# Transposing attention probabilities: from TensorE to VectorE blocks and SBUF-to-SBUF transfers

## The diff under test

- Probabilities are scaled on ScalarE (`share`), in place of VectorE.
- VectorE transposes each 32x32 block of a unit's probabilities in one instruction (`turn`) and writes them into `blocks`. The three off-diagonal block rows of each of four source partition groups are moved to their partitions by twelve transfers on the SyncE queue for every two units, the four diagonal ones by GpSimd copies.
- `weigh` reads the moved blocks through a strided view, in which the queries stand in another order; `keep` restores the order. It runs two groups behind.
- The output projection is summed pair by pair in PSUM (`put_out`), in banks that were used by the transposes, opened by a product with zeros; the ring of ten kept results becomes two buffers.
- Projections of keys and values come at other places in the group.

```diff
@@ -1175,7 +1173,7 @@
     dk, HD, HP = 64, 1024, 8
...
     U = G * TB
-    OR = 10
+    QB, KB = 4, 16
     NK, kT = early.NK, early.keys
@@ -1200,39 +1198,61 @@
         vs = [early.v[:], c.xn[:].rearrange("p (t j) d -> p t (j d)", t=TB)]
...
         p = c.sb(ctx, tag + "probs", [P, 3, 2, S], F32)
-        pT = c.sb(ctx, tag + "probs_T", [P, 2, 2, TB, S], F32)
-        oT = c.sb(ctx, tag + "o_T", [P, OR, S], F32)
+        blocks = c.sb(ctx, tag + "probs_blocks", [P, 2, KB, 128], F32)
+        pT = c.sb(ctx, tag + "probs_T", [P, 2, TB, 2, QB, 128], F32)
+        oT = c.sb(ctx, tag + "o_T", [P, 2, S], F32)
+        zero = c.sb(ctx, tag + "zero", [P, 1], BF16)
         ob = c.sb(ctx, tag + "out_biased", [P, TB, D], F32)
...
         s = c.ps(ctx, tag + "scores", [P, 2, 2, 512], F32)
-        tp = c.ps(ctx, tag + "probs_tp", [P, 2, TB, P], F32)
+        out = c.ps(ctx, tag + "out_acc", [P, TB, D], F32)
         op = c.ps(ctx, tag + "o_acc", [P, 512], F32)
         aux = c.ps(ctx, tag + "aux", [P, 512], F32)
-        (q_done, q_ready, k_done, k_ready, v_done, v_ready, s_done, m_done, e_done, rd_done, sc_done, turned, copied, w_done,
+        (q_done, q_ready, k_done, k_ready, v_done, v_ready, s_done, m_done, e_done, rd_done, sc_done, turned, stayed, w_done,
          oT_copied, out_done, out_read, x_ready, ln_asked, ln_done, rstd_done, x_renewed, chain) = (
-            c.sem(tag + n) for n in ("q_done q_ready k_done k_ready v_done v_ready s_done m_done e_done rd_done sc_done p_turned p_copied "
+            c.sem(tag + n) for n in ("q_done q_ready k_done k_ready v_done v_ready s_done m_done e_done rd_done sc_done p_turned p_stayed "
                                      "w_done oT_copied out_done out_read x_ready ln_asked ln_done rstd_done x_renewed "
...
 
-        def values_at(g, t):
-            b, r = divmod(g, HP)
-            slots = ((1, 1), (2, 1), (4, 1), (4, 2), (5, 1), (6, 1), (7, 1), (7, 2))
-            return (b + 1) * 8 + slots.index((r, t)) if b + 1 < B and (r, t) in slots else None
+        moved = [[c.sem(f"{tag}p_moved{i}{half}") for half in range(2)] for i in range(2)]
+        zero_set = c.sem(tag + "zero_set")
+        MOVES = QB * (QB - 1)
+        def value_at(g):
+            return HP + g - 2 if g >= 2 and HP + g - 2 < B * HP else None
+        def key_at(g):
+            return g + 2 if NK <= g + 2 < G else None
 
...
         def wait_values(eng, j):
-            wait_pos(eng, v_ready, j - 8)
-        def out_at(g, t):
-            b, r = divmod(g, HP)
-            slots = ((1, 2), (2, 2), (3, 1), (3, 2))
-            return (b - 1) * TB + slots.index((r, t)) if b >= 1 and (r, t) in slots else None
+            wait_pos(eng, v_ready, j - HP)
+        def wait_moved(eng, k):
+            g, half = divmod(k, 2)
+            eng.wait_ge(moved[g % 2][half], 16 * MOVES * (g // 2 + 1))
+            eng.wait_ge(stayed, QB * (k + 1))
+        def block_rows(i, k, kb):
+            return blocks[QB * 8 * i:QB * 8 * (i + 1), k % 2, kb::QB, :]
+        def turned_rows(i, k, kb):
+            g, half = divmod(k, 2)
+            return pT[QB * 8 * kb:QB * 8 * (kb + 1), g % 2, :, half, i, :]
+        def wait_turned(eng, k):
+            g = k // 2
+            eng.wait_ge(turned, 2 * k + 2)
+            wait_pos(eng, w_done, g - 1)
 
@@ -1252,12 +1272,18 @@
                                                 start=(k == 0), stop=(k == KD - 1))
...
 
-                def out_pairs(j, pairs, to):
-                    b, t = divmod(j, TB)
-                    for m in pairs:
-                        last = nc.tensor.matmul(to, oT[:, (b * HP + m) % OR, t * P:(t + 1) * P], wo[:, m, :],
-                                                start=(m == 0), stop=(m == HP - 1))
-                    return last
+                def put_out(g, t):
+                    b, m = divmod(g, HP)
+                    if t == 0:
+                        pe.wait_ge(oT_copied, g + 1)
+                    if m == 0 and t % 2 == 0:
+                        wait_pos(pe, out_read, (b - 1) * TB + t + 2 if b else 0)
+                        nc.tensor.matmul(out[:, t:t + 2, :].rearrange("p t d -> p (t d)"), c.identb[:], zero[:].to_broadcast([P, 2 * D]),
+                                         start=True, stop=False)
+                    last = nc.tensor.matmul(out[:, t, :], oT[:, g % 2, t * P:(t + 1) * P], wo[:, m, :],
+                                            start=False, stop=(m == HP - 1 and t % 2 == 1))
+                    if m == HP - 1 and t % 2 == 1:
+                        last.then_inc(out_done, 1)
 
@@ -1271,25 +1297,18 @@
                                                 kT[h * dk:(h + 1) * dk, g % NK, :], start=True, stop=True)
...
 
-                def turn(n):
-                    pe.wait_ge(sc_done, n + 1)
-                    wait_pos(pe, copied, 2 * n)
-                    for h in range(2):
-                        for kt in range(TB):
-                            last = nc.tensor.transpose(tp[:, h, kt, :], p[:, n % 3, h, kt * P:(kt + 1) * P], c.ident[:])
-                    last.then_inc(turned, 1)
                 def weigh(g, kt):
                     if kt == 0:
-                        pe.wait_ge(copied, 2 * TB * (g + 1))
-                        wait_values(pe, 8 * (g // HP + 1))
+                        wait_moved(pe, 2 * g)
+                        wait_moved(pe, 2 * g + 1)
+                        wait_values(pe, HP * (g // HP + 1))
 
...
                     v = vs[g // HP % 2]
+                    turned_p = pT[:, g % 2, kt, :, :, :].rearrange("p s i (t h b) -> p (s i t) h b", t=2, h=2)
                     for h in range(2):
                         at = (g % HP * 2 + h) * dk
-                        last = nc.tensor.matmul(op[h * dk:(h + 1) * dk, :], v[:, kt, at:at + dk], pT[:, g % 2, h, kt, :],
+                        last = nc.tensor.matmul(op[h * dk:(h + 1) * dk, :], v[:, kt, at:at + dk], turned_p[:, :, h, :],
                                                 start=(kt == 0), stop=(kt == TB - 1))
@@ -1299,56 +1318,61 @@
                 project(wq, c.xnT, 1, op[:], q_done)
...
                 scores(1)
-                nv, nout = 8, 0
                 pe.wait_ge(later_loaded, 64)
-                for n in range(U + TB):
+                pe.wait_ge(zero_set, 1)
+                for n in range(U + 2 * TB):
                     g, t = divmod(n, TB)
...
                         scores(n + 2)
-                    if t == 0 and g + 1 < G:
-                        pe.wait_ge(q_ready, g + 2)
-                        if g + 1 >= NK:
-                            project(wk, c.ctxT, g + 1, aux[:], k_done)
-                    j = values_at(g, t)
-                    if j is not None:
-                        wait_key(pe, g + 1)
-                        wait_values(pe, nv)
-                        values(j, aux[:])
-                        nv += 1
-                    j = out_at(g, t)
-                    if j is not None:
-                        if g + 1 < G:
-                            wait_key(pe, g + 1)
-                        wait_values(pe, nv)
-                        pe.wait_ge(oT_copied, (j // TB + 1) * HP)
-                        wait_pos(pe, out_read, nout)
-                        out_pairs(j, range(HP), aux[:, 0:D]).then_inc(out_done, 1)
-                        nout += 1
+                    if g >= 2:
+                        if t == 0:
+                            for kt in range(TB - 1):
+                                weigh(g - 2, kt)
+                        elif t == 1:
+                            weigh(g - 2, TB - 1)
+                        else:
+                            put_out(g - 2, 2 * t - 4)
+                            put_out(g - 2, 2 * t - 3)
+                    if t == 1 and value_at(g) is not None:
+                        pe.wait_ge(q_ready, min(g + 2, G))
+                        values(value_at(g), aux[:])
+                    if t == 2 and key_at(g) is not None:
+                        wait_values(pe, min(HP + g - 1, B * HP))
+                        project(wk, c.ctxT, g + 2, aux[:], k_done)
                     if t == 3 and g + 2 < G:
-                        wait_key(pe, g + 1)
-                        wait_values(pe, nv)
-                        wait_pos(pe, out_read, nout)
+                        if key_at(g) is not None:
+                            wait_key(pe, g + 2)
+                        else:
+                            pe.wait_ge(q_ready, g + 2)
+                            wait_values(pe, HP + g - 1)
                         project(wq, c.xnT, g + 2, aux[:], q_done)
-                    if n < U:
-                        turn(n)
-                    if g >= 1:
-                        weigh(g - 1, t)
-                pe.wait_ge(e_done, 2 * U)
-                pe.wait_ge(oT_copied, G - 1)
-                for t in range(TB):
-                    out_pairs((B - 1) * TB + t, range(HP - 1), s[:, t // 2, t % 2, 0:D])
-                pe.wait_ge(oT_copied, G)
```

(90 more changed lines are left out.)

## What the kernel has to compute

```python
# B, S, D, H, dk = 4, 512, 256, 16, 64
xn = layernorm(x)
q = (xn @ w_q + b_q) / 8
k, v = ctx @ w_k + b_k, ctx @ w_v + b_v          # each B x 16 x 512 x 64 after the split
p = softmax(q @ k.T)                             # 512 x 512 for each of 64 head and batch pairs
o = concat_heads(p @ v) @ w_o + b_o
x = x + layernorm(o) * ln_g + ln_b
```

## Where the time went without the edit

| what | before |
|---|---|
| median time | 3135.51 us |
| the three times | 3130.06, 3135.51, 3136.97 us |
| span of the profiled execution | 3127.7 us |
| TensorE matmuls busy | 2719.3 us (87%) |
| VectorE busy | 1875.5 us (60%) |
| ScalarE busy | 1724.2 us (55%) |
| GpSimd busy | 856.1 us (27%) |
| mean granted TensorE clock | 0.945 of full |

### Its profile

How to read it: one execution, slowest core, us unless ns; L and a number is a source line. 1 busy time by engine, 2 the same in 40 slices (tenths; PEclk the granted TensorE clock), 3 DMA queues, 4 the chain that set the end, 5 groups by cost and what they waited for, 6 DMA issues and landing times. The chain is left out here.

```text
span 3127.7 us, 43429 instructions
## 1 busy us (share of the span) xinstructions
PE 2719.3 (87%) x14726; PEld 1524.9 (49%) x14820; DVE 1875.5 (60%) x4748; ACT 1724.2 (55%) x2884; POOL 856.1 (27%) x958
## 2 busy tenths in 40 slices
PE   7899879959999999677699989999858888888887
PEld 4233349924444444333322247999624444444453
DVE  6777651155556565422688740111579999999963
ACT  3566521136555555211177732333169999999963
POOL 4101020030000000021300022000458888888840
PEclk9899989989999999888899999999979999999998
DMA  5211146620000000498212254999330010100001
GB/s 166 59 49 57 46 173 217 220 63 1 1 1 1 1 1 1 193 423 360 79 48 69 58 195 183 344 344 346 103 125 11 21 28 21 28 14 19 25 27 47
DMA packets 161834, 325.85 MB, mean 104 GB/s; under 512 B 29392, under 2 KB 128464, under 8 KB 138448
## 3 DMA queue, kind: packets, MB, share of 16 engines
q1 hardware_dynamic: 146384, 297.90, 27.3%
q0 software_dynamic: 4608, 12.59, 1.3%
q10 hardware_dynamic: 10624, 12.58, 1.2%
HBM read 273.71 MB, written 49.15 MB: 103 GB/s over the span
## 5 line engine op out<-in xcount | busy, mean ns | idle before, releaser
L3236 DVE TENSOR_TENSOR_SCAN L3x_behind<-L3x_first_exp,L3x_beside_scan 128x513 f32<-128x513 f32 x256 | 309.4, 1209 | 0.0
L3116 POOL TENSOR_TENSOR L3x_fade<-L3x_behind,L3x_apart 128x1024 f32<-128x1024 f32 x128 | 280.4, 2191 | 71.0 <-DVE L3x_behind L3236 47.5
L1370 ACT ACTIVATE L1x_probs<-L1x_scores,L1x_neg_max 128x512 f32<-128x512 f32 x256 | 173.7, 684 | 217.3 <-DVE L1x_neg_max L1422 217.3
L1422 DVE TENSOR_REDUCE L1x_neg_max<-L1x_scores 128x2 f32<-128x1024 f32 x128 | 156.5, 1224 | 142.2 <-PE L1x_scores L1270 142.2
L3154 ACT ACTIVATE L3x_first_exp<-L3x_scores,L3x_nm 128x512 f32<-128x512 f32 x256 | 229.6, 897 | 9.8 <-DVE L3x_nm L3228 9.7
L3182 ACT ACTIVATE L3x_probs_T<-L3x_probs_tp 128x512 f32<-128x512 f32 x256 | 205.5, 803 | 13.2 <-PE L3x_probs_tp L3044 13.2
L815 DVE CUSTOM_DVE_ANT_0 L0x_masked_scores<-L0x_s,L0x_mask_q 128x512 f32<-128x512 f32 x256 | 167.0, 685 | 61.5 <-issue 54.5
L3162 ACT ACTIVATE L3x_fade<-L3x_fade,L3x_rl 128x512 f32<-128x512 f32 x256 | 199.5, 948 | 0.0
L1702 ACT ACTIVATE L2f_hiddenT<-L2f_hidden_ps,L2f_b1s 128x128 f32<-128x128 f32 x312 | 97.7, 364 | 184.4 <-PE L2f_hidden_ps L1637 184.3
L810 DVE TENSOR_REDUCE L2x_neg_max<-L2x_s 128x1 f32<-128x512 f32 x256 | 164.6, 686 | 39.4 <-PE L2x_s L706 39.0
L3228 DVE TENSOR_REDUCE L3x_nm<-L3x_scores 128x1 f32<-128x512 f32 x256 | 172.9, 675 | 18.6 <-remote 17.3
(11 more groups left out here) (549 smaller groups left out, 6192.1 us busy)
## 6 DMA issues: line engine op xcount, KB each, us to landing
L2f_w1s<-in_L_w SPq DMA_DIRECT2D x39, 1024.0 KB, 7.8
L2f_w2s<-in_L_w SPq DMA_DIRECT2D x39, 1024.0 KB, 6.4
L1f_w1s<-in_L_w SPq DMA_DIRECT2D x32, 1024.0 KB, 18.2
L1f_w2s<-in_L_w SPq DMA_DIRECT2D x32, 1024.0 KB, 13.1
L0f_w1s<-in_L_w SPq DMA_DIRECT2D x16, 1024.0 KB, 6.2
L0f_w2s<-in_L_w SPq DMA_DIRECT2D x16, 1024.0 KB, 5.3
L0x_q_stack<-L0x_q_parts SPq DMA_DIRECT2D x96, 64.0 KB, 2.6
L0x_k_stack<-L0x_k_parts SPq DMA_DIRECT2D x96, 64.0 KB, 2.6
```

Source lines behind the costliest of these rows:

```text
L1370: nc.scalar.activation(p[:, n % 3, h, :], s[:, n % 2, h, :], ACT.Exp, bias=nmax[:, n % 4, h:h + 1], accum_out=den[:, n % 4, h:h + 1]).then ...
L3116: nc.gpsimd.tensor_tensor(fz[:, f:f + 2, :], bs[:, fb:fb + 2, 0:S], w, ALU.mult).then_inc(y_done, 1)
L3236: nc.vector.tensor_tensor_scan(bs[:, f, :], ex[:, t, :], beside[:, 0:1].to_broadcast([P, S + 1]), 0.0, ALU.add, ALU.bypass).then_inc(f_don ...
```

## A guess before measuring

VectorE and ScalarE's chain and TensorE's heaviest iterations were to hold a unit at 4.05 us: 65 us less over 128 units, about 5 us back for drain, 60 us in all. Forecast 3075 us, 3030 to 3165 us.

## On the chip

The kernel now needs 2.2% less time.

| what | before | after |
|---|---|---|
| median time | 3135.59 us | 3064.82 us |
| lowest to highest of 4 | 3130.06 to 3136.97 us | 3063.39 to 3066.75 us |
| ratio, 95% interval | | 0.9782 [0.9769, 0.9796] |
| span of the profiled execution | 3127.7 us | 3064.9 us (its own time 3066.75 us) |
| TensorE / VectorE / ScalarE / GpSimd busy in the span | 2719.3 / 1875.5 / 1724.2 / 856.1 us | 2617.1 / 1916.7 / 1756.2 / 1012.0 us |

The kernel became 70.8 us faster. The stage itself is read best from the maxima: VectorE makes one for each of the 128 units, so first and last start give the pace. The line of before is here beside that of after, both from the view of the tile of negated maxima (minimum, median and longest ns; first and last start in us).

A forecast was written before the change was run, and what follows sets the result against it.

The forecast's parts named there:

- The main cause: 64-wide attention stage: TensorE has no idle time; 1024 transposes leave it, 134.2 us, or 1.05 us a unit.
- A unit takes 4.05 us in place of 4.56: 64-wide attention stage: one 128-row query tile of a head pair gets 0.5 us shorter, 65 us over 128 units.
- VectorE's block transpose: VectorE, each unit: transposing 1024 elements takes the maxima's 1.2 us, hidden beside the exponentials; 0.96 us of scaling drops.
- One more group of drain: End of the 64-wide attention stage: one more group of drain gives back about 5 us of the gain.
- the chain of maxima and exponentials on VectorE and ScalarE: Within each unit: maxima, two exponentials, reciprocal, then next maxima; 3.3 to 3.4 us, about 4 us with key or value tile.
- TensorE's heaviest iterations: 64-wide attention stage: TensorE's heaviest iterations exceed 4 us, though without a gap a unit would take 3.5 us.
- Twelve transfers cost 5.1 us of issue for two units: Block moves: 12 transfers of 64 KB at 0.43 us issue each; landed after about 8 us, about 10 us available.
- The way to a slower kernel: Block moves in 512-byte pieces: at 0.8 us each, a round needs 9.6 us, kernel near 3180 us; slower 0.23.

## Review

### Why the prediction was right in time, and where its steps failed

The prediction was 3075 us (3030 to 3165), faster with a chance of 0.73; measured were 3064.8 us, 70.8 us less than before.

The main cause is the one it named: TensorE was busy 137 to 140 us of every 140 us in the middle of the 64-wide attention stage, and the change takes the probabilities' transposes from it, 1.05 us of the 4.57 us that a unit took (a unit is one tile of 128 queries of a head pair, a group is four of them). Shown by a run: with seven of eight of these transposes left out of the kernel before, and nothing else touched, the kernel took 3051.9 us, 84 us less than before. That is more than the whole change gained, so the gain does not need the new order of the output products and projections or the move of the normalising; what each of these gave or cost by itself was not measured.

- **A unit takes 4.05 us in place of 4.56.** It takes 4.00 us, and took 4.57 us. The number is right; what it was made of is right only in part, as the steps below show.
- **VectorE's block transpose costs about 1.2 us, hidden beside the exponentials.** It costs 1.24 us. The Trainium skill, Vector Engine (DVE) Microarchitecture Reference, section 3.8, says that the transpose path sustains one element per cycle and lane; the trace agrees in so far as 1024 elements a lane took 1.24 us, about as long as the maxima of as many (1.22 us). That it was hidden holds only in part: VectorE stood idle 63.7 us before these transposes, 9.8 us with half of the block transfers left out.
- **One more group of drain, 5 us.** The stretch behind the last maxima grew from 35.8 to 40.5 us. Right.
- **Without a gap TensorE would need 3.5 us a unit, and the chain of maxima and exponentials on VectorE and ScalarE keeps it above that: 3.3 to 3.4 us, about 4 us with a key or value tile, beside TensorE's heaviest iterations.** The chain is the step that failed. By the prediction's own figures it would make a group with a key and a value tile at least 14.6 us (two units at 4 us, two at 3.3 us). With half of the block transfers and the output products of six head pairs in eight left out, and the chain untouched, groups with a key, a value and a query tile took 14.2 us, 3.55 us a unit, and all units averaged 3.68 us. So the chain was not the limit at 4.00 us. What was: TensorE's own work, which is 3.5 us a unit only as the average of the stage. A group of the middle, with all three tiles, takes 15.4 us, 3.85 us a unit, and TensorE is busy 30.00 of 30 us there (1002 to 1032 us). This is what the prediction called the heaviest iterations; with only half of the transfers left out these groups stayed at 15.4 us. The other limit is that of the next step.
- **Twelve transfers cost 5.1 us of issue for two units, and the time is added up without them.** The term that was mis-sized: they cost 7.7 us. The row it rested on was of 64 KB transfers of another layer at 0.43 us; here one takes 0.60 us, and 0.645 us from one to the next. A group then needs 15.5 us of the SyncE queue, as much as TensorE's work. The runs show that this is a limit and not a coincidence. With six output products in eight left out, about 1.9 us less TensorE work in most groups, the kernel took 3062.8 us, hardly less than 3064.8 us, and the 768 issues filled 518 us as before. With half of the transfers left out it took 3033.9 us; with both, 3012.7 us. With all transfers but half of their bytes it took 3064.3 us, the issue still at 0.60 us: it is the issuing, not the bytes moved.
- **The way to a slower kernel: 0.8 us for each transfer would make a unit 4.9 us.** The mechanism was right and its size too large: 0.645 us for each, 7.7 us a round where this path had 9.6 us. (9.6 us for two units are 4.8 us a unit, not 4.9.)

So two errors met. The queue was taken for a distant danger at 5.1 us a round, and the chain on VectorE and ScalarE for a near limit. The true limits, TensorE's 15.4 us and the queue's 15.5 us a group, happened to lie where the estimate of 4.05 us a unit had put the wrong one: that the time came out so close is in part luck. The Trainium skill, DMA: Bandwidth & Descriptors, section Bandwidth, calls transfers under 64 KB dominated by descriptors. The run with half of the bytes had such transfers, 32 KB each: at the same number of pieces they landed 0.1 us sooner than those of 64 KB and saved none of the time, which agrees.

Where the rest of TensorE's 134 us went: about 31 us are held by the issuing (half of the transfers left out). Another part goes where one batch element gives way to the next: the two groups there took 5 to 7 us more than two others, three times, and TensorE stood 3 us before its first output product of the next element. With VectorE reading the summed output tiles earlier, so that this wait was gone, the kernel still took 3062.4 us: TensorE then waited for VectorE's kept results, 27.9 us in all in place of 19.5 us. At the first such place VectorE had itself waited 2.96 us for the block transfers, and its other work came on top; how the two share the delay stays open. What a unit would cost with a wholly free queue was not tried, and neither was the cost of ScalarE's normalising by itself.

### What to carry to other kernels

When work moves from a full engine to many small transfers, count the issues on the queue as an engine's work of their own: number times start-to-start distance (here 12 x 0.645 us for two units), set against the period of the loop, not against the latency that buffers must cover. Before cutting more work from an engine that looks full, take something from its neighbour as well: of two limits at about the same height, lowering one can show almost nothing (2 us for TensorE's alone) and lowering both much (52 us, where the queue's alone gave 31 us). Before removing a stall that is seen in a trace, look at what else the engine will wait for there: here as long a wait came back at another product.

### What the runs showed of the hardware

- Issuing a transfer of 64 KB on the SyncE queue took 0.60 us in 128 pieces of 512 bytes, and the same 0.60 us at 32 KB in 128 pieces of 256 bytes. In another layer, from DRAM, 64 KB in 64 pieces of 1 KB took 0.43 us. That fits a cost that goes with the pieces and not the bytes, but the source differs too, and the number of pieces alone was not varied.
- Such a transfer between SBUF partitions landed 2.0 us after its issue, 1.9 us with half of the bytes.
- A VectorE transpose of 128x1024 fp32 in 32x32 blocks took 1.24 us, and a GpSimd copy of 32x512 fp32 took 0.61 us.
- The granted TensorE clock was 1.00 in every window of the units before the change (678 to 1262 us), where TensorE was nearly always busy. In the kernel after it was 0.97 over 678 to 1150 us. Four times between 700 and 1160 us it was at the lower level for 3.4 us (from 742.9, 848.7, 978.4 and 1101.3 us), each time shortly after TensorE had stood still for 2.0 to 3.1 us; a wait of 3.2 us that ended at 1109.8 us was followed by none.
